# Eight tiles in place of four in the loop body of the gate stage

### Which function is being tuned?

```python
x = x + _L0_conv_ref(_gn(x), ...)      # first layer: norm, 128 state-space scans, projection
x = x + _L1_conv_ref(_gn(x), ...)      # second layer, the "gate"

def _L1_conv_ref(x, w1, b1, gn_gamma, gn_beta, w_dw, b_dw, w_pw, b_pw, w_fp, b_fp):
    gx = x.reshape(b * 32, cg, h, w)                                     # cg = 32 channels
    x_h, x_w = gx.mean(axis=3, keepdims=True), gx.mean(axis=2, keepdims=True)
    hw = jnp.einsum('oc,bcln->boln', w1, concat(x_h, x_w^T)) + b1
    xh_g, xw_g = hw[:, :, :h], hw[:, :, h:]
    gated = gx * sigmoid(xh_g) * sigmoid(xw_g^T)
    x1 = (gated - mu) / sqrt(var + EPS) * gn_gamma + gn_beta              # mu, var over the image
    x2 = w_pw @ (depthwise_conv_3x3(gx, w_dw) + b_dw) + b_pw
    fm = jnp.abs(jnp.fft.rfft2(gx, norm='ortho')).mean(axis=-1)
    freq_feat = bilinear_resize(fm, h, w)[:, None] * w_fp.sum(axis=1) + b_fp
    s1, s2 = softmax(x1.mean over the image), softmax(x2.mean over the image)
    wts = einsum('bc,bchw->bhw', s1, x2) + einsum('bc,bchw->bhw', s2, x1)
    return (gx * sigmoid(wts[:, None] + freq_feat)).reshape(b, c, h, w)
```

### What does the change do?

The body of the gate's loop holds eight steps (UN = 8) in place of four on every engine. The number of buffers for the normed tiles, that was UN as well, becomes a constant of its own, GX = 4, so it stays four. The loop runs 8 - 2 = 6 iterations of eight steps in place of 16 - 2 = 14 of four, and two bodies of eight steps, 16 in all, are unrolled behind it.

```diff
--- before.py
+++ after.py
@@ -1362,7 +1362,8 @@
 WP = W + 2
 TAPS = 9
 VROWS = 68
-UN = 4
+UN = 8
+GX = 4
 
 STAT, FREQ, GATE, OUT, DONE = 3, 2, 1, 0, -1
 
@@ -1402,7 +1403,7 @@
 
         x = [sb(f"x{j}", [P, L]) for j in range(2)]
         res = [sb(f"res{j}", [P, L]) for j in range(2)]
-        gx = [sb(f"gx{j}", [P, L]) for j in range(UN)]
+        gx = [sb(f"gx{j}", [P, L]) for j in range(GX)]
         gated = [sb(f"gated{j}", [P, L]) for j in range(2)]
         out = [sb(f"out{j}", [P, L]) for j in range(2)]
         xt = sb("xt", [96, 24 * P])
@@ -1588,7 +1589,7 @@
                         dst = take(i, e, ("xt", f))
                         for s in range(8):
                             ins = pe.transpose(dst[0:96, s // 4, s % 4 * P:(s % 4 + 1) * P],
-                                               gx[f % UN][:, (8 * e + s) * 96:(8 * e + s + 1) * 96], ident[:])
+                                               gx[f % GX][:, (8 * e + s) * 96:(8 * e + s + 1) * 96], ident[:])
                         ins.then_inc(S["xt_filled"], 1)
                 if on(OUT):
                     wait(pe, "gated_bias", i, k)
@@ -1628,7 +1629,7 @@
                     for a in range(2):
                         t = e * LC + a * HB
                         if on(FREQ):
-                            taps_in = pe.matmul(dst[0:TAPS * G, a, 0:HB], lhs_u[:], gx[f % UN][:, t:t + HB], start=True, stop=True)
+                            taps_in = pe.matmul(dst[0:TAPS * G, a, 0:HB], lhs_u[:], gx[f % GX][:, t:t + HB], start=True, stop=True)
                         if on(OUT):
                             gated_in = pe.matmul(dst[64:64 + G, a, 0:HB], lhs_g[:], gated[k % 2][:, t:t + HB], start=True,
                                                  stop=True, tile_position=(0, 64))
@@ -1767,7 +1768,7 @@
 
                     wait(dve, "gates_ready", i, g)
                     wait(dve, "gsum_filled", i, g - 2, per=3)
-                    dve.tensor_tensor(image(gated[g % 2][:]), image(gx[g % UN][:]),
+                    dve.tensor_tensor(image(gated[g % 2][:]), image(gx[g % GX][:]),
                                       gates[:, 0:H].rearrange("p (h o) -> p h o", o=1).broadcast_to([P, H, W]), ALU.mult
                                       ).then_inc(S["gated_rows"], 1)
                 if on(STAT):
@@ -1813,7 +1814,7 @@
                     dve.tensor_copy(chunks_in[:, 1:2], gstats[:, 5, 0:1])
                     dve.bn_aggr(gmv[:], gstats[:].rearrange("p a b -> p (a b)")).then_inc(S["gated_stats"], 1)
                 if on(FREQ):
-                    gf = image(gx[f % UN][:])
+                    gf = image(gx[f % GX][:])
                     dve.tensor_reduce(cols[:], gf.rearrange("p h w -> p w h"), X, ALU.add).then_inc(S["cols_ready"], 1)
                     wait(dve, "y_copied", i, f, per=3)
                     wait(dve, "products", i, f - 1)
@@ -1982,12 +1983,12 @@
                 if on(DONE):
                     wait(pool, "sigmoid_done", i, k - 1, per=3)
                     o = out[(k - 1) % 2]
-                    pool.tensor_tensor(o[:], o[:], gx[(k - 1) % UN][:], ALU.mult).then_inc(S["product_done"], 1)
+                    pool.tensor_tensor(o[:], o[:], gx[(k - 1) % GX][:], ALU.mult).then_inc(S["product_done"], 1)
                 if on(STAT):
                     wait(pool, "shift_ready", i, s_)
-                    wait(pool, "product_done", i, s_ - UN)
+                    wait(pool, "product_done", i, s_ - GX)
                     pool.tensor_tensor(norm_in[:], rstd[:], nb[:], ALU.mult)
-                    pool.tensor_scalar(gx[s_ % UN][:], x[s_ % 2][:], rstd[:], nb[:], ALU.mult, ALU.add).then_inc(S["gx_ready"], 1)
+                    pool.tensor_scalar(gx[s_ % GX][:], x[s_ % 2][:], rstd[:], nb[:], ALU.mult, ALU.add).then_inc(S["gx_ready"], 1)
 
             steps(pool, step)
```

### What does the profiler show before the change?

The page is one execution under the profiler, slowest core; times in us unless marked ns, Lnnn a source line. Parts: engine busy times, 40 slices in busy tenths (PEclk is TensorE's granted clock), DMA queues, the critical chain, the costliest instruction groups (busy, mean ns, idle before and its releaser), DMA issues. The chain is left out here.

```text
span 20387.3 us, 236366 instructions
## 1 busy us (share of the span) xinstructions
PE 15358.2 (75%) x59692; PEld 5858.8 (29%) x59692; DVE 17600.0 (86%) x14540; ACT 11469.0 (56%) x16181; POOL 15970.1 (78%) x5612
## 2 busy tenths in 40 slices
PE   6666777667777767677777777677777799989999
PEld 3211111111111111111111111111111455556666
DVE  5499999999999999999999999999999422258888
ACT  7666666666666666666666666666666211135555
POOL 4499999999999999999999999999999433324444
PEclk8766666666666666666666666666666899999999
DMA  5477777777777777777777777777777333323323
GB/s 208 148 177 175 179 177 175 179 177 174 179 177 175 179 177 175 179 177 175 178 177 178 177 174 179 178 174 179 177 174 178 116 112 111 111 83 117 110 110 112
DMA packets 1458824, 3295.80 MB, mean 162 GB/s; under 512 B 297201, under 2 KB 520196, under 8 KB 1430532
## 3 DMA queue, kind: packets, MB, share of 16 engines
q1 hardware_dynamic: 1457412, 3279.78, 62.3%
HBM read 2555.89 MB, written 700.71 MB: 160 GB/s over the span
## 5 line engine op out<-in xcount | busy, mean ns | idle before, releaser
L662 POOL TENSOR_TENSOR dbu<-du,bb 128x1536 f32<-128x1536 f32 x3072 | 10538.7, 3444 | 1022.9 <-DVE h L766 1002.6
L766 DVE TENSOR_TENSOR_SCAN h<-psum_da,dbu 128x768 f32<-128x768 f32 (+1 forms) x6144 | 10475.0, 1740 | 194.4 <-ACT psum_da L572 167.0
L572 ACT ACTIVATE psum_da<-delta,a_neg 128x768 f32<-128x768 f32 x6144 | 5516.7, 903 | 5006.9 <-DVE h L766 4954.3
L773 DVE TENSOR_TENSOR h<-h,psum_c 128x1536 f32<-128x1536 f32 x2304 | 3974.7, 1725 | 1.0 <-PE psum_c L409 1.0
L426 PE MATMUL psum_y<-h,fold 128*32 128x384 f32 x24576 | 3666.7, 708 | 1.3 <-DVE h L773 1.1
L409 PE MATMUL psum_c<-parts,pick 96*128 96x384 bf16 x2304 | 998.0, 433 | 3266.4 <-DVE h L773 3265.2
L670 POOL TENSOR_TENSOR h<-h,cb 128x1536 f32<-128x1536 f32 x768 | 2439.7, 3177 | 0.0
L1241 PE MATMUL proj_psum<-proj_y,proj_w 128*128 128x384 f32 x6144 | 1991.9, 487 | 17.2 <-ACT proj_y L1317 17.2
L409 PEld LDWEIGHTS psum_c<-parts,pick 96*128 96x128 bf16 x2304 | 233.1, 101 | 5565.6 <-DVE h L773 5471.7
L417 PE MATMUL psum_y<-u,diag_d 128*128 128x384 f32 x1536 | 1112.9, 879 | 531.3 <-DVE z L781 531.3
L1284 DVE SCALAR_TENSOR_TENSOR proj_xin<-proj_psum,proj_bias,proj_xin 128x768 f32<-128x768 f32 x192 | 195.3, 1017 | 1524.9 <-PE proj_psum L1241 1524.9
(11 more groups left out here) (240 smaller groups left out, 19975.4 us busy)
## 6 DMA issues: line engine op xcount, KB each, us to landing
delta<-delta_spill SPq DMA_DIRECT2D x1536, 384.0 KB, 7.0
du<-delta_spill SPq DMA_DIRECT2D x1536, 384.0 KB, 12.5
bb<-bc_spill SPq DMA_DIRECT2D x6144, 96.0 KB, 2.5
delta_spill<-delta SPq DMA_DIRECT2D x384, 384.0 KB, 2.9
delta_spill<-du SPq DMA_DIRECT2D x384, 384.0 KB, 3.2
cb<-bc_spill SPq DMA_DIRECT2D x1536, 96.0 KB, 2.5
xs<-normed_input SPq DMA_DIRECT2D x640, 192.0 KB, 3.3
norm_x<-in_x SPq DMA_DIRECT2D x192, 384.0 KB, 6.2
```

Source lines behind the costliest of these rows:

```text
L572: act.activation(psum_da[k % DA_RING][:, 1:LC + 1], delta4[k // DS % 2][:, b, :], ACT.Exp, scale=a_neg[:, g * DB + b:g * DB + b + 1]).then ...
L662: pool.tensor_tensor(dbu[k // 2 % DBU_RING][:, :, 1:LC + 1], du4[k // DS % 2][:, b:b + 2, :], spread(bb[g][:], 2, LC), ALU.mult).then_inc( ...
L766: dve.tensor_tensor_scan(hk[:, t:LC + 1], psum_da[k % DA_RING][:, t:LC + 1], dbu[k // 2 % DBU_RING][:, k % 2, t:LC + 1], 0.0, ALU.mult, AL ...
L773: dve.tensor_tensor(h[:, g * DB:(g + 1) * DB, t:t + HB], h[:, g * DB:(g + 1) * DB, t + 1:t + 1 + HB], spread(psum_c[:, 0:HB], DB, HB), ALU ...
```

### What were the times without the change?

| | |
|---|---|
| Time, median of 3 runs | 20391.88 us (20390.27 to 20393.62) |
| Profiled execution | 20389.5 us, span 20387.3 us |
| TensorE (PE) busy | 15358.2 us, 75% |
| VectorE (DVE) busy | 17600.0 us, 86% |
| ScalarE (ACT) busy | 11469.0 us, 56% |
| GpSimd (POOL) busy | 15970.1 us, 78% |
| 18500 to 19100 us (gate): PE / DVE / ACT / POOL busy | 572.00 / 524.73 / 328.05 / 258.62 us of 600 |
| the same stretch: granted TensorE clock, DMA share | 0.94, 0.30 |

### What was expected?

TensorE was taken to set the pace in the gate, the last 2,200 us or so. Eight jumps fewer at 6.5 to 8.2 us each give 52 to 66 us, 56 taken: 20336 us, range 20318 to 20364.

### Faster or slower?

The kernel needs nearly the same time, 0.25% less.

The changed kernel takes 20340.07 us (median of 10 runs, 20333.24 to 20344.04) against 20391.08 us (10 runs, 20382.73 to 20396.4). The ratio is 0.9975 with a 95% interval of 0.9965 to 0.9985: 51 us or 0.25% faster. The profiled execution has a span of 20335.3 us. All lines behind the changed constants stand one lower: the transform of line 1602 is now 1603, and VectorE's line 1763 is 1764.

The account below looks back on a forecast made before the run.

Parts of the forecast that it names:

- That the jump, and not the amount of code, brings the stop: Gate's loop: the transform's cut goes with the backward jump, as none appears where the loop is left at 20167.21 us.
- The price of a jump, 6.5 to 8.2 us, 7 taken: TensorE's chain in the gate: each backward jump costs 6.5 to 8.2 us; eight fewer give 52 to 66, 56 taken.
- the slower 33 matmuls behind it: Transform of line 1602 after a jump: 33 matmuls take 7.34 us after a 2.50 us stop; all 48 otherwise take 5.45.
- The 8.2 us: Price per jump over the gate's loop: 1988.5 us less 56 tiles at 33.6 us, divided by 13 jumps.
- That the longer body changes nothing else: Gate: arithmetic per tile, order and buffers stay the same; only the loop's backward jumps change, thirteen to five.
- The strongest way to slower: Gate's loop: TensorE stops every second tile, 24 stops for 13, 77 us more, about 20469 us; slower given 0.04.

### Why the prediction held, and where its steps were off

The cause of the outcome: the gate's pace is TensorE's, and each backward jump of TensorE's loop cost it about 6.5 us (a stop of 2.2 us, and matmuls that run some 4.4 us longer at half clock behind it); the change took away 8 of 13 jumps and made the kernel 51 us faster (20391.08 to 20340.07 us, ratio 0.9975, interval 0.9965 to 0.9985). With TensorE's loop alone at eight tiles per pass the kernel took 20334.84 us, ratio 0.9972; with every engine but TensorE at eight it took 20392.62 us, ratio 1.0001; with no jump of TensorE at all (all its tiles in straight code) the gate took 81.7 us less in the trace and the kernel 20292.79 us. 20336 us had been forecast, between 20318 and 20364.

- **That the jump, and not the amount of code, brings the stop.** The forecast read this from the one place where TensorE's loop is left for straight code without a stop. This held: with all 64 tiles of TensorE in straight code, no stop was left. With the loop two iterations shorter and 16 tiles unrolled behind it, two of the 13 stops went, and the median fell by 15 us (ratio 0.9992, interval 0.9982 to 1.0002; 8.6 us in the trace of the gate), not by 51.
- **The price of a jump, 6.5 to 8.2 us, 7 taken.** The lower end was right. At each jump TensorE's stop cuts the transform of a tile in two. Such a tile takes 40.5 us on average (13 in the trace of the kernel before) and one without a cut 33.95, which is 6.6. Eight of them are 53 us; the trace of the gate shows 54.4. Read tile by tile like this, a jump costs 6.1 to 6.7 us in all five kernels that have jumps. The length of the whole gate is a coarser measure: two jumps fewer gave 8.6 us, all 13 fewer 81.7 (6.3 each). The 8.2 us took the straight code at the end as 33.6 us per tile, from three tiles. In the changed kernel twelve tiles there take 409.5 us, 34.1 each. Three tiles were too few, since a tile without a jump takes about 33.2 or about 34.6 us (24 and 23 of the 47 behind the filling of the pipeline, in the kernel before).
- **Of what the price is made.** The forecast named the stop and the slower 33 matmuls behind it, and gave neither a share. The stop is 2.2 us (28.8 us in 13). The rest, some 4.4 us, is the half clock behind it: around one jump the granted clock is 1.00 before the stop, 0.50 for 7.5 us after it and 0.55 for the next 5.5. From before to after the stops shrank by 17.4 us, the transform's matmuls by 26.0 and the transposes that follow by 10.3. The share of the transposes is the least certain: behind all 13 stops they ran slowly, but without a jump they do so in about every second tile, and two kernels with five jumps each differ by 7.9 us in them.
- **That the longer body changes nothing else.** This step missed. The forecast had only the number of jumps change. But VectorE's body of four tiles was not loaded again at a jump (0.2 us lost, no packet in the instruction queue taken for VectorE's in 1,480 us of the gate); its body of eight is, and VectorE stops for about 6 us at each of five jumps. This cost little: at one of the five jumps TensorE waited 0.6 us longer for VectorE, at the others no longer than before. With TensorE's loop alone at eight, without these stops, the kernel was 5 us faster at the median than the changed one, less than the measurement resolves. With the stops alone (all engines but TensorE at eight) it was 3 us slower than before, which is no clearer. Even in the kernel whose TensorE has no loop, VectorE is busy only 465 and 462 us in two stretches of 500, so it has a little slack to take them up.
- **The strongest way to slower,** that the longer body is loaded worse and TensorE stops in every second tile of it, did not come: there were 5 stops, one for each jump.

The Trainium skill, "Runtime: NRT & Kernel Launch", section "Instruction fetch mechanics", has straight code loaded ahead in order, and a taken branch to code that isn't in the engine's buffer loaded first. The trace agrees on both counts: no stop in straight code of 64 tiles, 6 us for VectorE's jump to a body of eight at the head of that body, and 0.2 us for its jump to a body of four. TensorE's jump brings its stop too, about 2.2 us, but not at the head of the body.

Left open: why TensorE's stop comes 39 matmuls of the transposes and the transform into the body (24 and 15), and whether the transfers that run just then lengthen it (the DMA share is 0.97 or more in each of the first five stops of the kernel before). Neither was tried. Open too is why the clock falls behind TensorE's wait of 1.06 us in one tile and not in the next.

### What carries over to other kernels?

Where one engine sets the pace, count its backward jumps and read what follows one, not only the idle time at it: here a stop of 2.2 us cost 6.6, as TensorE ran at half clock behind it. Unroll the loop of that engine. Each engine can have its own count of tiles per pass: the four off the pace gained nothing from fewer jumps here, and VectorE's stop grew from 0.2 to 6 us with the longer body. To price such a thing, average over many tiles, for a difference of 1.4 us between single tiles was enough to move the price of a jump from 6.6 to 8.2 us.

### What did the runs show of the hardware that was not expected?

A tile without a jump takes one of two times, about 33.2 or about 34.6 us. The wait is the same in both: TensorE idles 1.06 us for VectorE ahead of the transposes of line 1615, and these then run at full clock or mostly at half. Two successive tiles in the timeline of PE, kernel before:

```profile
18362.68 4.46 PE L1615 MATMUL gate_ring<-gate_ident,gate_y 128*96 128x128 f32 x24 [1.06 <-DVE gate_y L1794]
...
18397.38 2.80 PE L1615 MATMUL gate_ring<-gate_ident,gate_y 128*96 128x128 f32 x24 [1.06 <-DVE gate_y L1794]
```

The granted clock is 0.61 over the first of these groups and 1.00 over the second.

And the kernel whose TensorE has no loop has a granted clock of 0.97 to 0.98 in each 500 us of the gate, where the kernel before has 0.93 to 0.95:

```profile
18180.00:18680.00 500.00, 481.43 (x2917) 330.42 (x2915) 465.06 (x830) 284.50 (x338) 227.48 (x74) 0.98 0.31 115
18680.00:19180.00 500.00, 481.71 (x2891) 333.62 (x2890) 462.39 (x822) 285.94 (x340) 227.75 (x73) 0.97 0.33 120
```

In 31 of 60 tiles of this kernel the transposes behind the short wait for VectorE (61.7 us in 58 waits) still run slowly, and these waits would be the next thing to look at.
